# Graph network on one core: weight products by eight source blocks for the first 24 blocks

### What does this kernel compute?

```python
# layer 2, for every edge, then a mean over the edges of a target
msgs = relu(concat(x[src], x[dst], edge_attr) @ mW1 + mb1) @ mW2 + mb2
agg = segment_sum(msgs, dst) / clip(count, 1)
# ... update of x ...
# layer 3
support = h @ weight
out = relu(segment_sum(edge_weight[:, None] * support[src], dst) + bias)
x = x + out
```

### What does the change do?

The sources are cut into three ranges of eight blocks (0 to 24) and five of four (24 to 44). A group of a wide range has eight products that add up in one PSUM tile, in step 1 of each quad; its two windows of the weight matrix use two of the six buffers. A wide range starts when all eight blocks have their support. Where groups have four products, three go to two quads at first, and two to each quad from the 197th group on.

```diff
+RANGES = [(0, 8), (8, 16), (16, 24)] + [(lo, lo + CHUNK) for lo in range(24, EARLY_CHUNKS * CHUNK, CHUNK)]
+
 def group_schedule():
-    groups = [(c, d) for c in range(EARLY_CHUNKS) for d in range(BLOCKS)]
-    ready = [DONE[(c + 1) * CHUNK - 1] + LAG["support"] + 1 for c in range(EARLY_CHUNKS)]
+    groups = [(c, d) for c in range(len(RANGES)) for d in range(BLOCKS)]
+    ready = [DONE[hi - 1] + LAG["support"] + 1 for lo, hi in RANGES]
     at, k = [], 0
     for m in range(QN):
-        for u in ((1, 3) if m % 2 == 0 or k >= (EARLY_CHUNKS - 2) * BLOCKS else (2,)):
+        wide = k < len(groups) and RANGES[groups[k][0]][1] - RANGES[groups[k][0]][0] > CHUNK
+        for u in ((1,) if wide else (1, 3) if m % 2 == 0 or k >= 4 * BLOCKS else (2,)):
             if k < len(groups) and m >= ready[groups[k][0]]:
                 at.append(m * QUAD + u)
                 k += 1
...
+PIECES = [(k, lo, d) for k, (c, d) in enumerate(GROUPS_OF) for lo in range(RANGES[c][0], RANGES[c][1], CHUNK)]
+PIECES_OF = {}
+for _w, (_k, _lo, _d) in enumerate(PIECES):
+    PIECES_OF.setdefault(_k, []).append(_w)
...
-for _k, _step in enumerate(GROUP_STEP):
-    _n = position_of(GROUP_STEP[_k - EWN]) + 4 if _k >= EWN else position_of(_step) - 4
-    WINDOW_LOADS.setdefault(_n, []).append(_k)
+for _w, (_k, _lo, _d) in enumerate(PIECES):
+    _n = position_of(GROUP_STEP[PIECES[_w - EWN][0]]) + 4 if _w >= EWN else position_of(GROUP_STEP[_k]) - 4
+    WINDOW_LOADS.setdefault(_n, []).append(_w)
...
-            def edge_window(k):
-                c, d = GROUPS_OF[k]
-                if k >= EWN:
-                    sp.wait_ge(sum_ready, GROUP_STEP[k - EWN] + 1)
-                sp.dma_start(EW[k % EWN], weight_mat[d, :, c * CHUNK * P:(c + 1) * CHUNK * P]).then_inc(ew_in[k % EWN], 16)
+            def edge_window(w):
+                _, lo, d = PIECES[w]
+                if w >= EWN:
+                    sp.wait_ge(sum_ready, GROUP_STEP[PIECES[w - EWN][0]] + 1)
+                sp.dma_start(EW[w % EWN], weight_mat[d, :, lo * P:(lo + CHUNK) * P]).then_inc(ew_in[w % EWN], 16)
...
             def weight_group(k, u):
                 c, d = GROUPS_OF[k]
-                pe.wait_ge(ew_in[k % EWN], 16 * (k // EWN + 1))
+                lo, hi = RANGES[c]
                 if d == 0:
-                    pe.wait_ge(node_free, NODE_USES["support", (c + 1) * CHUNK - 1])
-                for j in range(CHUNK):
-                    mm = pe.matmul(PS[4 + u][:, 3 * F:4 * F], EW[k % EWN][:, j * P:(j + 1) * P], T1[:, c * CHUNK + j, :], start=(j == 0), stop=(j == CHUNK - 1))
+                    pe.wait_ge(node_free, NODE_USES["support", hi - 1])
+                for w in PIECES_OF[k]:
+                    pe.wait_ge(ew_in[w % EWN], 16 * (w // EWN + 1))
+                    for j in range(CHUNK):
+                        h = PIECES[w][1] + j
+                        mm = pe.matmul(PS[4 + u][:, 3 * F:4 * F], EW[w % EWN][:, j * P:(j + 1) * P], T1[:, h, :], start=(h == lo), stop=(h == hi - 1))
                 return mm
```

More of the change, by code:

```diff
@@ L726, in edge_loads @@
                         attr_rows(i, q, first)
-                    for k in WINDOW_LOADS.get(n, ()):
-                        edge_window(k)
+                    for w in WINDOW_LOADS.get(n, ()):
+                        edge_window(w)
                     due(n, "x_row", x_row)
```

### What does the profiler show before the change?

How to read it: one execution, slowest core, us unless ns; L and a number is a source line. 1 busy time by engine, 2 the same in 40 slices (tenths; PEclk the granted TensorE clock), 3 DMA queues, 4 the chain that set the end, 5 groups by cost and what they waited for, 6 DMA issues and landing times.

```text
span 4954.7 us, 115774 instructions
## 1 busy us (share of the span) xinstructions
PE 4510.4 (91%) x36490; PEld 3804.1 (77%) x36490; DVE 3472.0 (70%) x9487; ACT 1865.4 (38%) x4197; POOL 2099.0 (42%) x2575
## 2 busy tenths in 40 slices
PE   1799999999877899989999999999989999999998
PEld 1799999999855688888888888888866666666665
DVE  7899999999667777777777777777654454444444
ACT  2566566566512212212211212221244454444445
POOL 7411111111177777777777777777311111111000
PEclk8899999999999899999999999999999999999999
DMA  6345444544555577767666776776665545554554
GB/s 178 143 198 217 207 194 211 217 195 200 203 137 134 162 208 208 208 198 209 204 204 203 206 205 208 205 215 194 210 207 185 184 179 182 190 186 174 190 182 156
DMA packets 555657, 953.07 MB, mean 192 GB/s; under 512 B 116612, under 2 KB 417780, under 8 KB 523972
## 3 DMA queue, kind: packets, MB, share of 16 engines
q1 hardware_dynamic: 278579, 703.02, 39.3%
q0 software_dynamic: 58304, 121.69, 9.5%
q10 hardware_dynamic: 218448, 124.48, 8.9%
HBM read 695.13 MB, written 253.77 MB: 192 GB/s over the span
## 4 chain that ended last, share of the span: by engine, by line
PE 65%; DVE 12%; issue 8%; POOL 6%; DMA 4%; ACTq 3%; ACT 1%; DVEq 1%; SPq 0%; POOLq 0%
PE ps L1612 23%; PE ps L1312 9%; PE ps L1409 9%; PE ps L1529 7%; POOL BIG L872 4%; PE ps L1296 4%; PE ps L1298 4%; PE ps L1398 4%; DVE ACC L2101 2%; DMA BIG<-table,IDX 2%; ACTq L1062 2%; DVE BIG L1959 2%; DVE T L1879 2%; DVE BIG L1879 2%; DMA BIG<-in_edge_attr 1%
## 5 line engine op out<-in xcount | busy, mean ns | idle before, releaser
L872 POOL DMA_INDIRECT BIG<-table,IDX x1664 | 1651.0, 992 | 537.2 <-issue 467.2
L1409 PE MATMUL ps<-BIG 128*128 128x257 f32 x3328 | 937.2, 407 | 54.9 <-DVE ACC L2101 26.9
L2101 DVE TENSOR_TENSOR ACC<-ACC,ps 128x257 f32 x1664 | 699.9, 421 | 386.3 <-DVE ACC L2101 130.2
L1409 PEld LDWEIGHTS ps<-BIG 128*128 128x128 f32 x3328 | 590.7, 200 | 173.8 <-DVE ACC L2101 44.9
L1312 PE MATMUL ps<-H,ACC 128*128 128x128 f32 x4802 | 690.0, 284 | 0.0
L1398 PE MATMUL ps<-T,BIG 128*128 x3328 | 588.6, 299 | 32.7 <-DVE BIG L1952 32.5
L1312 PEld LDWEIGHTS ps<-H,ACC 128*128 128x128 f32 x4802 | 588.0, 191 | 0.2 <-ACT ACC L1021 0.2
L1398 PEld LDWEIGHTS ps<-T,BIG 128*128 128x128 f32 x3328 | 522.7, 193 | 79.5 <-issue 53.6
L1021 ACT ACTIVATE BIG<-ps 128x392 bf16<-128x392 f32 x784 | 390.2, 498 | 468.4 <-PE ps L1298 468.4
L1049 ACT ACTIVATE IDX<-SRC 128x4 int32<-128x4 uint16 x416 | 84.6, 204 | 1206.3 <-DVE BIG L1959 1179.7
L2265 DVE TENSOR_TENSOR NODE<-NODE,ps 128x128 f32<-128x128 f32 x441 | 126.6, 287 | 546.4 <-PE ps L1612 536.3
(11 more groups left out here) (277 smaller groups left out, 8307.1 us busy)
## 6 DMA issues: line engine op xcount, KB each, us to landing
weight_mat<-ACC SPq DMA_DIRECT2D x49, 3136.0 KB, 9.2
REL_WT<-count_mat SPq DMA_DIRECT2D x73, 1568.0 KB, 6.5
BIG<-count_mat SPq DMA_DIRECT2D x72, 1568.0 KB, 6.6
count_mat<-BIG SPq DMA_DIRECT2D x49, 1568.0 KB, 12.8
REL_WT<-weight_mat SPq DMA_DIRECT2D x270, 256.0 KB
BIG<-rel_tab ACTq DMA_DIRECT2D x416, 128.0 KB
BIG<-in_edge_attr SPq DMA_DIRECT2D x832, 64.0 KB
BIG<-in_edge_attr ACTq DMA_DIRECT2D x832, 64.0 KB
```

What stands on the lines that cost most here:

```text
L872: pool.indirect_dma_start(G[:, q * QUAD + u, :], None, tables[1], bass.IndirectOffsetOnAxis(ap=IDX[:, q, u:u + 1], axis=0)).then_inc(gathe ...
L1409: return pe.matmul(PS[4 + u][:, 0:2 * F + 1], D[k * QUAD + u], HE[:, k * QUAD + u, :], start=True, stop=True)
L2101: last = dve.tensor_tensor(to, to, bank_[:, 0:2 * F + 1], ALU.add)
```

### How fast was the old version?

| | us |
|---|---|
| median time | 4967.94 |
| the profiled execution's own time | 4956.73 |
| its span | 4954.7 |
| TensorE matmul busy | 4510.4 (91%) |
| VectorE busy | 3472.0 (70%) |
| GpSimd busy | 2099.0 (42%) |
| gathers (line 872), 1664 | 1651.0 |

### What was predicted before the run?

GpSimd's gathers were taken to set the edge stage's pace, at 1.290 us a gather. From 4968 us, less 4 us of waits for row numbers, it came to about 4964 us, range 4945 to 4983 us.

### Faster or slower?

The kernel needs nearly the same time, 0.11% more.

The changed kernel takes 4968.2 us (median of 41 runs, 4957.98 to 4977.76; one more of 4985.33 us is on record and not among them) where the kernel before takes 4962.42 us (median of 42 runs, 4955.61 to 4972.5). The ratio is 1.0011 with a 95% interval of 1.0006 to 1.0015: some 6 us slower, small and clear of noise. The spread of either kernel is wider than that. The profiled execution of the change took 4976.65 us, 8 us over its median, and the one before took 4956.73 us, 6 us under its own, so the two profiles show the difference larger than it is.

A forecast was written before the change was run, and what follows sets the result against it.

The forecast's parts named there:

- no change: Whole kernel: time within 0.3% of before, chance 0.72; faster by over 0.3% 0.13, slower by over 0.3% 0.15.
- That GpSimd sets the pace: Edge stage: GpSimd's gathers set the pace, 1.290 us a gather and 5.16 us a quad, whatever TensorE's busy share.
- That 147 adds less on VectorE are worth next to nothing: Edge stage: 147 adds of 0.283 us leave VectorE, 41.6 us, with next to nothing of it on the path.
- That eight products a quad would keep the pace, as a stretch of the kernel before did: Edge stage: eight products a quad keep 5.16 us, as in 120 us with two groups in each quad.
- That the waits for row numbers could only shrink, by 4 us: GpSimd, 1700 to 3500 us: 31.1 us of waits for row numbers, 0.3 us each; 4 us counted as gain.
- The slow way that the forecast named: Eight products in one step, some 2.15 us, delay VectorE and row numbers: 0.15 us in 147 quads, 22 us, 4990 us.
- from the last gather on, which the forecast had unchanged: End of the edge stage and all after it: same 21 groups behind the edge steps, so this part stays.

### Why the forecast of "no change" was wrong by a few microseconds

The forecast was a fall of 4 us, to 4964 us; the kernel became 6 us slower, 4968.2 us against 4962.42. That 4964 lies near 4968.2 is luck: the forecast started from a median of three executions, 4967.94 us, that was 5.5 us too high. Taken from 4962.42 us, its fall of 4 us gives 4958 us.

**Main cause.** The change puts eight weight products into each quad of edge steps (the work of four gathers), where there were six on average. TensorE is then busy for 95% of the time, and the rest is its waits for the one PSUM bank that the node steps share, so a long wait there is no longer made good in time; VectorE, the row numbers and at last the gathers of GpSimd, which set the pace of the edge stage, come late. The pauses between the gathers are 507 us when nothing is late (0.305 us for each, GpSimd's own issue). They grew from 507.4 to 526.2 us in the profiled executions, and the median grew by 6 us. Two runs show the two halves of the cause. With six products a quad and the loads, steps and adds of the change, the kernel took 4956.85 us, with pauses of 508.0 us. With eight products but the node chain moved by one quad, so that TensorE's 58.7 us of waiting in front of one transpose went and only 30.9 us came up at another, it took 4959.85 us in place of 4968.2, with pauses of 507.1 us. The same move on the kernel before gave 6 us as well (4956.62 us), so the move is not a cure of this change alone.

**That GpSimd sets the pace: right.** Where nothing is late, its 1664 gathers and 0.305 us between two of them fill the stage, and the best any variant did was to bring the pauses back to that. The Trainium skill, "Perfetto Trace Analysis", section "What 'DMA-bound' means", calls one such case the DMA sequencer: the issuing engine's track is solid with DMA slices, and these are the building of descriptors, not the movement of data. The trace of the change fits it in part: gathers fill 1644.3 of the 2170 us from the first to the last, and 0.305 us lie between two of them where nothing is late, so the track is full but for GpSimd's own issue. Whether a gather's 0.955 us are the building of descriptors, no run here shows.

**That 147 adds less on VectorE are worth next to nothing: not contradicted.** With each group of eight products split into two groups of four, and so with all adds of the kernel before, the time was 4968.4 us, the same as the change's 4968.2. That run also takes the long step away, so it shows only that the two together come to nothing. The Trainium skill, "Perfetto Trace Analysis", section "Optimizing Scalar/DVE Operations", says that grouping into larger operations can help if the engine is saturated. VectorE was busy for about 75% of such stretches before the change, and grouping the adds brought no gain that a run shows, which agrees.

**That eight products a quad would keep the pace, as a stretch of the kernel before did: this step failed.** The forecast took it from 120 us in which TensorE was 96% busy and GpSimd kept its 1.290 us a gather. That reading, 93 gathers counted in 120 us, resolves about 1%, some 20 us over the stage (an estimate from these numbers). The stretch was 25 quads long, in one execution, and followed one of six products on average. The change runs at eight for 49 quads three times over, and later for 49, 25 and 14 quads with 5 and 9 quads without products between them. In the first of these stretches TensorE was idle for 13.2 of 250 us, and 13.1 us of them were waits, most at the node bank: it had no other time left. From 2300 to 2700 us of the kernel before its idle time was all waits too, but 30.8 of 400 us. A block of nodes is due every 8.5 quads. With a quad of 5.16 us and TensorE busy for 95% of it, 2.2 us are free between two blocks, all waits included; at 92%, as before the change, 3.5 us (an estimate from these numbers). One wait of 3.47 us, with some 1.7 us more behind it while the granted clock was at 0.53 and 0.73, takes more than that, and GpSimd waited 3.11 us at its end. Not every dense stretch lost: in the profile of the change the real waits were 8 us in the first wide stretch, 2 us in the second, none in the third, and 9 us in the groups of four at the end. So a dense stretch leaves room for a late gather and doesn't make each one late.

**That the waits for row numbers could only shrink, by 4 us: wrong in sign.** The forecast saw 102 such waits of 0.3 us, as long as an issue, and took it that they were all there was. They were no waits, as it said itself, so there was nothing to shrink; and the profile it read was of a quick execution, 4956.73 us against a median of 4962.42. Two more profiles of the kernel before, at 4959.69 and 4963.09 us, have 2.8 and 5.6 us of real waits. The path from TensorE over VectorE and ScalarE to the gathers was already at its limit now and then, and the change made such waits longer, 19.2 us in its one profile.

**The slow way that the forecast named: the right path, the wrong cause and size.** It said that one long step would hold VectorE up in order, with the row numbers and the gathers behind it, for 22 us. The path is what the trace shows, link by link, for one wait of 3.11 us. But splitting the step into two of four products left the loss at 5.6 us, so over the whole kernel the number of products in a quad is what counts, not their being in one step.

**What was ruled out, and what stays open.** Ruled out are the doubled loads per group: with the same loads and fewer products the loss was gone, and in the changed kernel no weight product waited for a window of the weight matrix. Three points are open. First, whether the one long step adds something where the wide groups lie: real waits there were 10.2 us in the profile of the change and 2.4 us with the groups split, but behind that part, where these two kernels have the same schedule, 8.9 and 15.3 us. Second, why the change's profile took 5.1 us longer from the last gather on, which the forecast had unchanged. Third, whether the change still costs anything with the node chain moved: it took 4959.85 us, and the kernel before with that same move 4956.62 us, but their intervals overlap (0.9981 to 0.9999 and 0.9977 to 0.9995 of the kernel before).

### What carries over to other kernels?

An engine just under the one that sets the pace needs free time for its own waits. Compare the idle time that it has between two such waits with the length of a long one, 2.2 us against 3.47 us here: work that is moved onto it can make the pacing engine late long before it is busy all the time. Spread such work evenly, or shorten the waits first. A short dense stretch in a trace doesn't show that a long one will hold, and a count of 93 can't show a loss of 0.1%. When a forecast rests on "this engine never waits", look whether the profiled execution is a typical one: compare its own time with the median.

### What did the runs show that was not expected?

ScalarE's issuing of four row loads of 64 KB took 3.07 us in the quad shown, and 1.85 and 1.87 us the next two times; while it issued, a copy out of PSUM stood behind it in order, and TensorE stood behind that copy.

After this wait of 3.47 us TensorE's granted clock was 0.53 for 2.1 us and 0.73 for the next 2.6 us, and four products took 2.05 us in place of 1.03: the wait cost TensorE about half as much again (an estimate from these numbers).

Moving the node chain by one quad, which was made only as a test, took 6 us from the kernel before (4956.62 us), as much as the change had cost.
